# Weights, rotary tables and the first MLP chunk prepared in earlier stages of a three-part kernel

### Which function is being tuned?

```python
xn = layernorm(x)                                  # x: (4, 1024, 256)
x = x + attention(xn) @ out_proj + ffn(xn)         # causal attention, 16 heads of 16

def ffn(x):                                        # two layers
    for l in range(2):
        h = shift_token(x)                         # second half of the columns one token late
        q, k, v = split(h @ wqkv[l])               # 8 heads of 64
        q, k = l2norm(q) * qs[l], l2norm(k) * ks[l]
        q, k = rotary_xpos(q, k)                   # cos, sin, scale by position
        o = local_attention(q, k, v)               # windows of 128 and the one before
        x = x + o @ wo[l]
        h = shift_token(x)
        h = layernorm(h) * lg[l] + lb[l]
        a, g = split(h @ w1[l] + b1[l])            # 2 x 682
        x = x + (a * gelu(g)) @ w2[l] + b2[l]
    return x
```

### What does the change do?

The split weights wqkv_s and wo_s, the rotary tables and their scales get memory of their own that lives through the whole kernel; while project runs, it holds that block's transposed inputs and weights. Layer 0's scales and tables are loaded in the attend block, and VectorE alone makes both parts of its weights and scales the tables there, around the last two pairs. The tables are multiplied in place, and loaded again for layer 1 during layer 0's MLP. In the local layers chunk 0's input is loaded four windows before the end, into memory that the windows don't use; its statistics are made after step 28, its normalisation before step 30, its transposes (into ps_q and ps_k) within step 31, and its affine and split before the last window's outputs. The splits of w1 and w2 each move to the gap ahead of one of the last two steps, or behind the last.

```diff
-        weights_in = sem("l_weights_in")
+        weights_in, weights_hi, weights_split = sem("l_weights_in"), sem("l_weights_hi"), sem("l_weights_split")
+        trig_in, trig_scaled, q_negated = sem("l_trig_in"), sem("l_trig_scaled"), sem("l_q_negated")
+        split_s = tensor(top, "split_s", [P, 2 * KE * 3 * INNER + 2 * PAIRS * E], F32R)
+        wqkv_s = split_s[:, 0:2 * KE * 3 * INNER].rearrange("p (s k n) -> p s k n", s=2, k=KE)
+        wo_s = split_s[:, 2 * KE * 3 * INNER:2 * KE * 3 * INNER + 2 * PAIRS * E].rearrange("p (s k n) -> p s k n", s=2, k=PAIRS)
+        tables = tensor(top, "tables", [P, PER_BATCH * 4 * DL])
+        rotary = tables[:].rearrange("p (w s c d) -> p w s c d", w=PER_BATCH, s=2, c=2)
+        scale_t = tensor(top, "scale_t", [P, 4, DL])
+        first_layer = (wqkv_s, wo_s, tables, rotary, scale_t, weights_hi, weights_split, trig_in, trig_scaled, q_negated)
...
             load_qkv_weights(sp, 0, w_qkv, w_o, w_raw, weights_in)
+            sp.dma_start(scale_t[:], qk_scale[0]).then_inc(weights_in, 16)
+            sp.dma_start(tables[:].rearrange("p (w f d) -> p w f d", w=PER_BATCH, f=4), trig).then_inc(trig_in, 16)
...
-            for j in range(RING):
+            def split_weights(n, dst, at, k, cols):
+                raw = w_raw[:, at:at + k * cols].rearrange("p (k n) -> p k n", k=k)
+                dve.tensor_copy(dst[:, HI], raw).then_inc(weights_hi, 1)
+                dve.wait_ge(weights_hi, n + 1)
+                dve.tensor_tensor(dst[:, LO], raw, dst[:, HI], ALU.subtract).then_inc(weights_split, 1)
+
+            def scale_rotary():
+                dve.tensor_scalar(scale_t[:, 0:2, :], scale_t[:, 0:2, :], -1.0, None, ALU.mult).then_inc(q_negated, 1)
+                dve.wait_ge(q_negated, 1)
+                dve.wait_ge(trig_in, 16)
+                whole = rotary.rearrange("p w s c d -> p w (s c) d")
+                dve.tensor_tensor(whole, whole,
+                                  scale_t[:].unsqueeze(1).broadcast_to([P, PER_BATCH, 4, DL]), ALU.mult).then_inc(trig_scaled, 1)
+
+            for j in range(RING - 2):
                 step(TURNS - 1, j)
+            dve.wait_ge(weights_in, 3 * 16)
+            split_weights(0, wqkv_s, 0, KE, 3 * INNER)
+            step(TURNS - 1, RING - 2)
+            split_weights(1, wo_s, KE * 3 * INNER, PAIRS, E)
+            scale_rotary()
+            step(TURNS - 1, RING - 1)
             invert_sums(TURNS - 1, RING - 1)
...
+    fin_first, attn_in = plain.take(CT, E), plain.take(CT, E)
     stats, mean_var = plain.take(CT, 6), plain.take(CT, 2)
     var_eps, rstd = plain.take(CT), plain.take(CT)
-    attn_in, x_in = plain.take(CT, E), plain.take(CT, E)
-    attn_t = wo_s[:].rearrange("p s k n -> p (s k n)").rearrange("p (s k n) -> p s k n", s=2, k=KE)
+    beyond = plain.at
+    plain.at = rounded.at = 0
+    gate = [plain.take(CHUNK)]
+    fin = [fin_first, plain.take(CT, E)]
+    fres = [plain.take(CT, E)]
+    affine = plain.take(KE, CHUNK)
+    gate.append(plain.take(CHUNK))
+    fres.append(plain.take(CT, E))
+    fout = [plain.take(CT, E) for _ in range(2)]
+    hidden = [plain.take(CHUNK) for _ in range(2)]
+    x_in = plain.take(CT, E)
+    assert plain.at <= beyond - 2 * CT * E
+    attn_t = wo_s.rearrange("p s k n -> p (s k n)").rearrange("p (s k n) -> p s k n", s=2, k=KE)
+    hid = rounded.take(2, HT, CHUNK)
     ft = rounded.take(2, KE, CHUNK)
...
+    def turned_f(i, j, f):
+
+        return (ps_q, ps_k)[f] if is_first(i, j) else ps_ft[:, f, :]
...
                     for j in range(2):
                         window(l, i, j)
-                inverse_deviation(l, 0, 0)
+                        if (i, j) == (WI - 1, 0):
+                            inverse_deviation(l, 0, 0)
                 input_lo(l, 0, 0)
...
-            sp.dma_start(trig_t[:], trig).then_inc(trig_in, 16)
-            sp.wait_ge(trig_in, 16)
...
-                sp.dma_start(scale_t[:], qk_scale[l]).then_inc(weights_in, 16)
-                sp.dma_start(gb[:], ln_gb[l]).then_inc(weights_in, 16)
+                if l:
+                    sp.dma_start(gb[:], ln_gb[l]).then_inc(weights_in, 16)
                 for j in range(2):
                     load_h(l, 0, j)
                     load_res(l, 0, j)
+                if not l:
+                    sp.dma_start(gb[:], ln_gb[l]).then_inc(weights_in, 16)
                 sp.wait_ge(weights_split, 4 * l + 2)
...
                 window(l, WI - 3, 1, load_next=False)
                 for j in range(2):
+                    sp.wait_ge(mid_out[j], 16 * (WI * l + WI - 3))
+                load_f(l, 0, 0)
+                if last:
+                    load_attn(0)
+                for j in range(2):
                     window(l, WI - 2, j, load_next=False)
                 for j in range(2):
                     window(l, WI - 1, j, load_next=False, load_residual=False)
                 for j in range(2):
                     sp.wait_ge(mid_out[j], 16 * WI * (l + 1))
+                load_f(l, 0, 1)
                 for j in range(2):
-                    load_f(l, 0, j)
                     load_fres(l, 0, j)
                 if last:
-                    load_attn(0)
                     load_x(0, 0)
                 if not last:
                     sp.wait_ge(weights_split, 4 * l + 4)
                     load_qkv_weights(sp, l + 1, w_qkv, w_o, w_raw, weights_in)
+                    sp.dma_start(scale_t[:], qk_scale[l + 1]).then_inc(weights_in, 16)
+                    sp.dma_start(tables[:].rearrange("p (w f d) -> p w f d", w=PER_BATCH, f=4), trig).then_inc(trig_in, 16)
...
+                if mlp:
+                    pe.wait_ge(v_kept, WINDOWS * (l + 1))
+                    turn_f(l, 0, 0)
                 for p in range(PAIRS):
                     turn_prob(l, i, j, p)
...
+                if is_first(i, j):
+                    pe.wait_ge(y_ready, WINDOWS * (l + 1))
+                    pe.wait_ge(weights_split, 4 * l + 3)
                 pe.wait_ge(f_lo, KE * (t + 1))
...
+                if is_first(i, j):
+                    pe.wait_ge(weights_split, 4 * l + 4)
...
-                step(l, WI - 1, 1, next2=False, next3=False)
+                step(l, WI - 1, 1, next2=False, next3=False, mlp=True)
                 for p in range(PAIRS):
                     weighted(l, WI - 1, 1, p)
                 project_out(l, WI - 1, 1)
-                pe.wait_ge(weights_split, 4 * l + 4)
-                turn_f(l, 0, 0)
...
-                act.wait_ge(weights_in, (QKV_IN + MLP_IN) * l + QKV_IN)
-                weights_hi_parts(((wqkv_s, KE, 3 * INNER), (wo_s, PAIRS, E)))
+                if l:
+                    act.wait_ge(weights_in, (QKV_IN + MLP_IN) * l + QKV_IN)
+                    weights_hi_parts(((wqkv_s, KE, 3 * INNER), (wo_s, PAIRS, E)))
...
+                act.wait_ge(weights_in, (QKV_IN + MLP_IN) * (l + 1))
+                weights_hi_parts(((w1_s, KE, W1C),))
                 step(l, WI - 1, 0, next2=False)
-                act.wait_ge(weights_in, (QKV_IN + MLP_IN) * (l + 1))
-                weights_hi_parts(((w1_s, KE, W1C), (w2_s, HT, E)))
+                weights_hi_parts(((w2_s, HT, E),), KE * W1C)
                 step(l, WI - 1, 1, next2=False)
+                affine_tiles(l, 0, 0)
                 outputs_hi(l, WI - 1, 1)
-                affine_tiles(l, 0, 0)
...
-                dve.wait_ge(weights_in, (QKV_IN + MLP_IN) * l + QKV_IN)
-                split_weights(l, 0, ((wqkv_s, KE, 3 * INNER), (wo_s, PAIRS, E)))
-                dve.tensor_scalar(scale_t[:, 0:2, :], scale_t[:, 0:2, :], -1.0, None, ALU.mult).then_inc(q_negated, 1)
-                dve.wait_ge(q_negated, l + 1)
-                dve.tensor_tensor(rotary[:].rearrange("p w s c d -> p w (s c) d"), trig_t[:],
-                                  scale_t[:].unsqueeze(1).broadcast_to([P, PER_BATCH, 4, DL]), ALU.mult).then_inc(trig_scaled, 1)
+                if l:
+                    dve.wait_ge(weights_in, (QKV_IN + MLP_IN) * l + QKV_IN)
+                    split_weights(l, 0, ((wqkv_s, KE, 3 * INNER), (wo_s, PAIRS, E)))
+                    dve.tensor_scalar(scale_t[:, 0:2, :], scale_t[:, 0:2, :], -1.0, None, ALU.mult).then_inc(q_negated, 1)
+                    dve.wait_ge(q_negated, l + 1)
+                    dve.wait_ge(trig_in, 16 * (l + 1))
+                    whole = rotary.rearrange("p w s c d -> p w (s c) d")
+                    dve.tensor_tensor(whole, whole, scale_t[:].unsqueeze(1).broadcast_to([P, PER_BATCH, 4, DL]), ALU.mult).then_inc(trig_scaled, 1)
                 dve.wait_ge(trig_scaled, l + 1)
...
-                for j in range(2):
-                    step(l, WI - 1, j, next2=False)
+                        if (i, j) == (WI - 2, 0):
+                            deviation(l, 0, 0)
+                layer_norm(l, 0, 0)
+                step(l, WI - 1, 0, next2=False)
+                dve.wait_ge(weights_in, (QKV_IN + MLP_IN) * (l + 1))
+                split_weights(l, 2, ((w1_s, KE, W1C),))
```

(78 more changed lines are left out.)

### What does the profiler show before the change?

One profiled execution on the slowest core, in us unless ns is written; L12 is line 12 of the kernel. 1 busy time (PEld: TensorE's weight loads), 2 busy tenths in 40 slices (PEclk: granted clock), 3 DMA queues, 4 the chain that ended last, 5 costly groups with the idle time before them and its releaser, 6 DMA issues.

```text
span 1949.8 us, 42498 instructions
## 1 busy us (share of the span) xinstructions
PE 1767.2 (91%) x14144; PEld 1355.8 (70%) x14144; DVE 1456.5 (75%) x4480; ACT 1172.3 (60%) x2748; POOL 817.0 (42%) x863
## 2 busy tenths in 40 slices
PE   6668999999966999999996999689999999689998
PEld 5554544444525888888875888678888888578888
DVE  6349999999926889888874555378888888655653
ACT  3225888888864777777772333257777777533332
POOL 1002333333324555555533544255555555245554
PEclk9877999999987999999997999889999999989999
DMA  4652222333212111011103221121110110132330
GB/s 163 227 216 78 62 67 74 78 78 78 63 54 74 34 34 34 28 31 34 31 20 100 66 65 54 36 69 34 34 32 27 34 34 29 55 103 65 97 98 33
DMA packets 120927, 127.84 MB, mean 66 GB/s; under 512 B 13588, under 2 KB 104488, under 8 KB 120632
## 3 DMA queue, kind: packets, MB, share of 16 engines
q1 hardware_dynamic: 120760, 125.72, 21.8%
HBM read 83.12 MB, written 42.49 MB: 64 GB/s over the span
## 4 chain that ended last, share of the span: by engine, by line
PE 33%; DVE 18%; POOL 12%; issue 3%; ACT 2%; DMA 1%; DVEq 0%; SPq 0%; POOLq 0%; ACTq 0%
PE l_ps_s L1423 6%; PE l_ps_k L404 6%; DVE plain L1684 4%; PE l_ps_h L404 4%; PE l_ps_o L404 4%; POOL plain L1087 3%; POOL plain L1092 3%; PE l_ps_q L404 3%; POOL plain L1085 3%; DVE plain L1738 3%; DVE plain L1674 2%; DVE plain L1656 2%; DVE plain L1660 2%; PE l_ps_s L1312 2%; PE l_ps_o L1335 2%
## 5 line engine op out<-in xcount | busy, mean ns | idle before, releaser
L814 ACT ACTIVATE prob<-ps_t 128x512 f32<-128x512 f32 x576 | 313.3, 598 | 61.6 <-PE ps_t L738 56.4
L1085 POOL TENSOR_TENSOR plain<-plain 128x512 f32<-128x512 f32 x128 | 164.6, 1286 | 401.7 <-DVE plain L1660 391.2
L1505 ACT ACTIVATE plain<-plain 128x256 f32<-128x256 f32 x512 | 253.6, 498 | 69.3 <-DVE plain L1674 68.9
L875 DVE CUSTOM_DVE_ANT_0 ps_s<-ps_s,causal 128x512 f32<-128x512 f32 (+3 forms) x512 | 234.7, 520 | 4.2 <-PE ps_s L699 1.0
L404 PE MATMUL l_ps_k<-wqkv_s,rounded 128*128 128x512 f32 x768 | 217.1, 419 | 10.6 <-DVE rounded L1632 10.4
L596 POOL TENSOR_SCALAR_AFFINE_SELECT prob<-prob 128x256 f32<-128x256 f32 x256 | 99.8, 408 | 276.5 <-ACT prob L814 276.5
L764 PE MATMUL ps_o<-prob,vs 128*32 128x256 f32 (+1 forms) x2816 | 185.5, 352 | 2.9 <-POOL prob L596 0.9
L404 PEld LDWEIGHTS l_ps_k<-wqkv_s,rounded 128*128 128x128 f32 x768 | 137.3, 192 | 60.4 <-issue 19.9
L881 DVE TENSOR_REDUCE minus_far<-ps_s 128x1 f32<-128x512 f32 x256 | 161.8, 683 | 18.5 <-PE ps_s L699 15.3
L1684 DVE TENSOR_SCALAR plain<-plain 128x256 f32<-128x256 f32 x512 | 157.9, 351 | 9.1
L738 PE MATMUL ps_t<-qs,ks 50*128 50x512 f32 (+3 forms) x768 | 145.6, 416 | 6.2 <-ACT prob L814 4.6
(11 more groups left out here) (147 smaller groups left out, 3759.7 us busy)
## 6 DMA issues: line engine op xcount, KB each, us to landing
q_parts<-shared SPq DMA_DIRECT2D x32, 256.0 KB
k_parts<-shared SPq DMA_DIRECT2D x32, 256.0 KB
qs<-q_parts SPq DMA_DIRECT2D x64, 128.0 KB, 2.8
ks<-k_parts SPq DMA_DIRECT2D x64, 128.0 KB, 2.9
plain<-layer_in SPq DMA_DIRECT2D x128, 64.0 KB, 1.9
plain<-layer_in SPq DMA_DIRECT2D x64, 128.0 KB, 2.2
layer_mid<-plain SPq DMA_DIRECT2D x64, 128.0 KB, 1.7
plain<-layer_mid SPq DMA_DIRECT2D x32, 256.0 KB, 5.1
```

Of the source, the lines that this page charges most:

```text
L814: act.activation(buffer_of(j, n)[:, h], ps_t[:, bank_of("tile", n, h)], ACT.Exp).then_inc(p_ready, 1)
L875: ins = dve.tensor_tensor_reduce(made, made, causal[:, CHUNK - n:CHUNK], -1.0, -NEG, ALU.add, ALU.min, minus_max[half][:, h, t:t + 1])
L1085: pool.tensor_tensor(side(unit, s), straight[:, s], crossed[:, s], ALU.add).then_inc(added, 1)
L1505: ins = act.activation(prob[p][:, h2, :], prob[p][:, h2, :], ACT.Exp, bias=minus_max[:, h:h + 1], scale=-1.0, accum_out=row_sum[:, h:h + 1])
```

### How long did it take before?

| what | value |
|---|---|
| median of three runs | 1956.94 us (1953.04 to 1960.67) |
| profiled execution | 1951.6 us, span 1949.8 us, mean granted clock 0.957 |
| busy: PE, PEld, DVE, ACT, POOL | 91%, 70%, 75%, 60%, 42% |
| chain: end of the attend block, first local projection | 580.50 us, 598.21 us |
| chain, layer 0: last window's sum stored from, first MLP product | 1027.33 us, 1043.41 us |
| chain, layer 0 to 1: chunk stored until, first local projection | 1256.82 us, 1269.54 us |
| chain, layer 1: last window's sum stored from, first MLP product | 1696.67 us, 1714.27 us |

### What did the forecast say?

The prediction took the kernel as bound stage by stage, TensorE waiting at three seams. Attention to local -13, MLPs -35, extra attention work +1, one table load fewer -0.3: -47 us, 1910; forecast 1911 us, range 1901 to 1923.

### Faster or slower?

Change in run time: -1.6%.

Four runs of the changed kernel took 1913.82 to 1926.33 us, median 1925.34; four runs of the kernel before took 1953.04 to 1960.67, median 1956.01. The ratio is 0.9838, interval 0.9802 to 0.9874: 1.6% faster, 2 us beyond the slow end of the forecast range (1901 to 1923). The profiled execution took 1926.33 us, with a span of 1924.5 (1949.8 before).

A forecast was written before the change was run, and what follows sets the result against it.

The forecast's parts named there:

- The start of the local block: From attention's end to the first local projection: weight splits and table work move into the last two attention pairs, -13 us.
- The seams into the MLP: From last residual sum to first MLP product, in each layer: preparation goes ahead, nearly all of 16.1 us goes.
- The splits in the last attention pairs at 1 us: In the last attention pairs: VectorE's copies beside GpSimd's masks may cost 1 us.
- The two layers at -17.4 us each: Seam, clock, ScalarE's split and added work of each local layer and its MLP together: -17.4 us per layer, twice -35.
- ScalarE's smaller split: In the last step of each layer, ScalarE's 3.92 us weight split kept VectorE waiting 6.91 us; a smaller half gives -2.4 us.
- The clock: First MLP products after the idle time, 2.93 us for six against 1.36 later: some 1.5 of 3 us lost should return.
- The new work: In each layer: statistics, normalisation, affine ahead of the output copy, and the second chunk's late-loaded input, +2.5 us.
- Nothing for the beginning of the attention: Attention from the start to VectorE's last maximum: change forecast as 0.
- The feared way to lose, a lower clock all over: Whole kernel: mean granted clock falls from 0.957 to 0.92, adding 71 us, ending at 1981; chance of slower 0.01.

### Why the prediction missed, and what made the kernel faster

The kernel got 1.6% faster because three stretches in which TensorE waited for preparations were taken out. Between the profiled executions, the wait before the first local projection went from 17.65 to 4.68 us, the one between the last window and the MLP from 16.08 to 0.05 us in layer 0 and from 15.64 to 0.04 in layer 1: 44.6 us. With the MLP part undone and the rest kept, ten runs had a median of 1948.33 us, against 1954.68 for the kernel before and 1916.5 for the changed one beside it, so the MLP part is some 80% of the gain. The forecast was 1911 us (1901 to 1923); the kernel took 1925.34, and 1916.5 when it ran again, 1911 to 1926 in all eight runs.

Between the profiles 25.3 us were gained and 47 forecast. Of the 22 us or so that are missing, 9.7 lie at the beginning of the attention, where the forecast had nothing, 6.8 in the last attention pairs, and 5.7 in the two local layers. Four of the eight runs of the changed kernel lie inside the forecast range and four beyond it, so that the first median lies outside is partly chance; that these terms were wrong is not. (The forecast's terms per layer add up to -17.5 us and not to -17.4, and its sum of 1910 us became 1911; neither matters here.)

**The start of the local block: right.** Forecast -13 us, by leaving only a load of tokens, a turn and a split; measured -12.97.

**The seams into the MLP: right.** Forecast that nearly all of 16.1 us goes; measured 16.03 and 15.60.

**The splits in the last attention pairs at 1 us: the step that failed.** The prediction saw VectorE without scores there and counted the splits of layer 0's weights, moved into that place, as free but for 1 us. The last pairs, from VectorE's last maximum to the end of the attention, took 41.11 us in place of 33.33. VectorE's copy (1.76 us) and subtraction (3.44 us) ran from 556.80 without a break, and GpSimd's masks beside them took 1.80 and 2.97 us in place of 0.41 and 0.77; TensorE waited for the masks, its granted clock fell from 1.00 to 0.50, from 2.4 to 1.2 GHz, and stayed there for 24 us, of which TensorE was busy for 23.90. With the splits taken out of the last pairs these took 33.47 us at clock 1.00; with the same splits left there but each started just behind a mask, the longest in two halves, 33.36 us, also at 1.00, and the median was 1913.59. In three profiles with the splits ahead of the masks the last pairs took 41.11, 42.22 and 35.91 us: the held-up masks with a short fall of the clock cost 2.6 us, and what follows the fall differs. Moved in this way the split gains little: with it in the local block, it took 43.75 us from the last maximum to the first local projection, against 45.79, 46.90 and 40.60 with it beside the masks, and 38.04 with it between them.

The Trainium skill, page "SBUF — State Buffer", section "Who interferes with whom", says of VectorE in a mode with two ports, which copies can enter, and GpSimd: "Whoever issues first gets the shared pair for the whole instruction"; a VectorE operation on two SBUF inputs contends with a GpSimd instruction that reads SBUF. By that rule the masks had to wait for whole instructions, and the trace agrees: they end at 558.82 and 562.65, within 0.7 us of the ends of the copy (558.56) and the subtraction (562.03).

**The two layers at -17.4 us each: one term too large, one met in one layer only, and one cost too small in layer 1.** Layer 0 gave 15.1 us and layer 1 13.9, from the first projection of the layer to the end of its MLP in the two profiled executions.
- ScalarE's smaller split in the step that scores the last window (step 31), now 1.48 us in place of 3.92, was to give 2.4 us. The step went from 14.37 to 13.67 us in layer 0, from 13.78 to 13.38 in layer 1. VectorE's 6.91 us of idle time was not all ScalarE's doing: TensorE's own products stand ahead of the scores, and in the kernel before it had waited only 0.68 us for ScalarE behind the last of them; after the change it does them (1.97 us from 1016.27) right up to the scores. What TensorE would meet once ScalarE's wait was gone, the prediction did not ask.
- The clock was to give 1.5 us back. In layer 0 the first products took 2.93 and 2.56 us, as before; in layer 1 1.40 and 1.38 in place of 2.56 and 2.15, and layer 1 from its first MLP work to its end became 2.15 us shorter.
- The new work was put at 2.5 us. The step that holds the statistics went from 12.79 to 14.76 us in layer 0 and from 12.80 to 15.50 in layer 1; VectorE stood idle 0.83 and 1.97 us ahead of them, for their input: the load comes only behind the store of window 27. In layer 1 the last window's output took another 1.3 us more (7.19 against 5.85). So this was sized rightly for layer 0 and too small for layer 1.

**Nothing for the beginning of the attention: it took 9.66 us.** The profiled execution reached the last maximum that much later, because its clock rose at about 195 us and not at 172. The instructions up to there are the same within 0.14 us. The change loads 1 MB more at this point, and in the five profiles of kernels with that load the rise came at about 195, 190, 231, 198 and 194 us. That the one profile of the kernel before has 172 may be chance or the load; no run moved the load alone, so the cause stays open. The late rise is not enough to explain which executions are short: the shortest one profiled (1909.4 us) had the rise at 190.

**The feared way to lose, a lower clock all over: not met.** The mean granted clock was 0.957 before and 0.954 after, and 0.956 to 0.967 in the other seven runs of the changed kernel; the forecast had feared 0.92.

### What carries over to other kernels?

An engine that is idle is not yet a free place: ask which other engine its work will hold up, and who waits for that one. Here a copy of 1.76 us and a subtraction of 3.44 us, in nobody's way by the semaphores, cost the stage 2.6 to 8.9 us; started behind the short operations that others wait for, they cost nothing (33.36 us against 33.33).

Preparation that hangs on nothing from the last step belongs ahead of it: a chain of store, load, statistics and transposes of 16 us went to 0.05 us. Its input has to be loaded early enough too: here VectorE, which now has the work in the middle of a step, stood idle 0.83 us for it in one layer and 1.97 in the other.

Before a wait is credited to the engine that ended it, look at what the waiting chain would have met next: cutting ScalarE's 3.92 us to 1.48 gave 0.4 to 0.7 us, since TensorE had work of its own there until 0.68 us before the scores.

### What did the runs show of the hardware?

After the stop at the end of the first block (TensorE was busy 0.00 of 6.00 us from 130 to 136 in the changed kernel) TensorE's clock stays at 0.50 for a time that differs widely between executions, although TensorE is busy without a gap from 172 us on: in five profiles with the same instructions up to there it rose at about 190, 194, 195, 198 and 231 us, and in the one of the kernel before, which loads 1 MB less there, at 172. In the execution with the latest rise TensorE was busy 24.00 of 24.00 us from 196 to 220 at 0.50. Among the five, the latest rise went with a last maximum 16.6 us later than the earliest (569.38 against 552.83); against the kernel before it is 22 us, 1.1% of the kernel and more than half of what the change gains. The Trainium skill, page "TensorE: Matmul & The Clock Gate", Part 1, calls the warm-up "run-variable" and has 6, 11 or 14 matmuls at the low level for one kernel. These traces agree that it varies, by as much as 41 us between two of the five, but here it is far longer: from 172 to 196 us alone the changed kernel ran 167 matmuls (82 and 85), nearly all at the low level, where the kernel before ran 278 at the high one.

A fall of the clock in dense work was also short in one execution and long in another: after the same held-up masks TensorE ran at 0.50 for 24 us in one execution of the changed kernel, and for about 3.5 us in sum in another (0.91 over 7.2 us and 0.73 over the next 4, at two levels of 1.00 and 0.50).
